# Whole fp32 sums in the second chunk of a graph layer, and GRU products with h from f16 halves

## The edit

All 16 pieces of the second chunk (slots 16 to 31) are whole; before, these were the pieces at slots 16 to 19, 30 and 31. The products of the three hidden weights with h become three f16 products each, of high and low halves. ScalarE makes the high half of the turned h in a second activation and VectorE the low half; the weights are split once. Scales are moved into the weights of r and z and into the activations. From the second chunk on h is turned at the last slot of the chunk's sum instead of two slots earlier. Chunk 0 gets its own step table. The argument and value of the candidate share a buffer, as do r and the kept part.

```diff
-WHOLE, FIRST_WHOLE = 2, 4
+WHOLE, FIRST_SPLIT = 2, 2 * NPC
-HALVES_ORDER = (2, 3, 4, 5, 6, 0, 1, 7)
-LOW_HALVES_AT = {16: 2, 18: 3, 20: 4, 22: 5, 24: 6, 25: 0, 26: 1, 27: 7}
+LOW_HALVES_AT = {16: 0, 18: 1, 20: 2, 22: 3, 24: 4, 25: 5, 26: 6, 27: 7}
+FIRST_STEP = {
+    "h turned": -3, "hT": -2, "sums taken": -3, "msg product": 2, "msgT": 1, "r, z and hn products": 3, "r, z and hn": 2, "reset part": 4, "in product": 4, "candidate's argument": 5, "candidate": 7, "kept part": 7, "gru turned": 8, "residual": 7, "centred": 9, "norms": 11, "invert": 11, "h1": 12, "keys turned": 14, "keys high": 12, "keys low": 12, "norms kept": 11, "h low": -2,
+}
 STEP = {
-    "h turned": -3, "hT": -2, ... "r, z and hn": 4, "in product": 4, ... "norms kept": 11,
+    "h turned": -1, "hT": 0, ... "r, z and hn": 4, "in product": 5, ... "norms kept": 9, "h low": 0,
 LAST_STEP = {
-    "h turned": -6, "hT": -5, "h products": -3,
+    "h turned": -6, "hT": -6, "h products": -3, ... "h low": -5,
...
         def whole(n):
-        return n < NPC + FIRST_WHOLE or n % NPC >= NPC - WHOLE
+        return n < FIRST_SPLIT or n % NPC >= NPC - WHOLE
...
             if g >= 2:
                 act.wait_ge(s_g, g - 1)
-            nc.scalar.activation(hT[:, g % 2, :], GA, ACT.Copy, scale=1.0 / W_SCALE).then_inc(s_hT, 1)
+            nc.scalar.activation(hT[:, g % 2, :], GA, ACT.Copy, scale=1.0 / A_SCALE).then_inc(s_hT, 1)
+            if g:
+                act.wait_ge(s_zps, g)
+            nc.scalar.activation(hT_hi[:, :], GA, ACT.Copy, scale=1.0 / A_SCALE).then_inc(s_hTh, 1)
+        def split_weights():
+            act.wait_ge(s_w, 16)
+            nc.scalar.activation(wT[:, 1:3, :], wT[:, 1:3, :], ACT.Copy, scale=G_SCALE).then_inc(s_ws, 1)
+            nc.scalar.activation(wh_hi[:, :, :], wT[:, 4:7, :], ACT.Copy, scale=H_SCALE).then_inc(s_wh, 1)
...
+        def low_of_h(g):
+            dve.wait_ge(s_hT, g + 1)
+            dve.wait_ge(s_hTh, g + 1)
+            if g:
+                dve.wait_ge(s_zps, g)
+            nc.vector.tensor_tensor(hT_lo[:, :], hT[:, g % 2, :], hT_hi[:, :], ALU.subtract).then_inc(s_hTl, 1)
...
+        def product_of_h(dst, w, stop):
+            pe.wait_ge(s_ws, 1)
+            pe.wait_ge(s_wh, 2)
+            nc.tensor.matmul(dst, lhsT=wh_hi[:, w - 4, :], rhs=hT_hi[:, :], start=True, stop=False, skip_group_check=True)
+            nc.tensor.matmul(dst, lhsT=wh_lo[:, w - 4, :], rhs=hT_hi[:, :], start=False, stop=False, skip_group_check=True)
+            return nc.tensor.matmul(dst, lhsT=wh_hi[:, w - 4, :], rhs=hT_lo[:, :], start=False, stop=stop,
+                                    skip_group_check=True)
...
         def gates(g):
-            h = hT[:, g % 2, :]
-            pe.wait_ge(s_hT, g + 1)
+            pe.wait_ge(s_hTl, g + 1)
             if g:
                 pe.wait_ge(s_x1, g)
-            product(GC, 4, h, stop=False)
+            product_of_h(GC, 4, stop=False)
             pe.wait_ge(s_msg, g + 1)
             product(GC, 1, msgT[:, :], start=False).then_inc(s_rps, 1)
-            product(GB, 6, h).then_inc(s_hnps, 1)
-            product(GA, 5, h, stop=False)
+            product_of_h(GB, 6, stop=True).then_inc(s_hnps, 1)
+            product_of_h(GA, 5, stop=False)
             product(GA, 2, msgT[:, :], start=False).then_inc(s_zps, 1)
```

More of the change, by code:

```diff
@@ L33 @@
 L_SCALE = H_SCALE * Q_SCALE
+G_SCALE = H_SCALE * H_SCALE
 NORM_INV_MAX = 0.7071
+FIRST_STEP = {
+    "h turned": -3, "hT": -2, "sums taken": -3, "msg product": 2, "msgT": 1, "r, z and hn products": 3, "r, z and hn": 2, "reset part": 4, "in product": 4, "candidate's argument": 5, "candidate": 7, "kept part": 7, "gru turned": 8, "residual": 7, "centred": 9, "norms": 11, "invert": 11, "h1": 12, "keys turned": 14, "keys high": 12, "keys low": 12, "norms kept": 11, "h low": -2,
+}
 STEP = {
[L37 to L40, removed]
+    "h turned": -1, "hT": 0, "sums taken": -3, "msg product": 2, "msgT": 1, "r, z and hn products": 3, "r, z and hn": 4, "reset part": 4, "in product": 5, "candidate's argument": 5, "candidate": 7, "kept part": 7, "gru turned": 8, "residual": 8, "centred": 9, "norms": 11, "invert": 11, "h1": 12, "keys turned": 14, "keys high": 12, "keys low": 12, "norms kept": 9, "h low": 0,
 }
 LAST_STEP = {
-    "h turned": -6, "hT": -5, "h products": -3, "hn": -2, "sums taken": 0, "msg product": 0, "msgT": 0,
-    "message products": 1, "r and z": 1, "reset part": 1, "candidate's argument": 1, "candidate": 2, "kept part": 2,
-    "gru turned": 4, "residual": 3, "centred": 4, "norms": 4, "centred turned": 7, "last keys": 5, "invert": 5, "h1": 6,
+    "h turned": -6, "hT": -6, "h products": -3, "hn": -2, "sums taken": 0, "msg product": 0, "msgT": 0, "message products": 1, "r and z": 1, "reset part": 1, "candidate's argument": 1, "candidate": 2, "kept part": 2, "gru turned": 4, "residual": 3, "centred": 4, "norms": 4, "centred turned": 7, "last keys": 5, "invert": 5, "h1": 6, "h low": -5,
 }
 LAG = 2
+WEIGHTS_AT = NPC - 1
 SPACING = 3
@@ L54, with steps @@
 TAIL_WEIGH = (-1, 1, 2, 4, 5, 6, 10, 11, 12, 13, 14)
+def steps(g):
+    return FIRST_STEP if g == 0 else STEP
 def tile_slots():
@@ L61, in tile_slots @@
     for t in range(TAIL):
-        s = max(s + SPACING, NPC * (t // R + 1) + STEP["keys turned"] + LAG)
+        s = max(s + SPACING, NPC * (t // R + 1) + steps(t // R)["keys turned"] + LAG)
         slots.append(s)
@@ L108, in build_program @@
     wT = sb("wT", [P, 7, D])
+    wh_hi = sb("wh_hi", [P, 3, D], f16)
+    wh_lo = sb("wh_lo", [P, 3, D], f16)
     bias = sb("bias", [P, 7])
@@ L128, in build_program @@
     hT = sb("hT", [P, 2, CH])
+    hT_hi = sb("hT_hi", [P, CH], f16)
+    hT_lo = sb("hT_lo", [P, CH], f16)
     msgT = sb("msgT", [P, CH])
@@ L133, in build_program @@
     tT = sb("tT", [P, CH])
-    nT = sb("nT", [P, CH])
-    dT = sb("dT", [P, CH])
+    nT = tT
+    dT = rT
     x1_own = sb("x1_own", [P, R, D])
@@ L193, in build_program @@
     s_hT = sem("hT_ready")
+    s_ws = sem("weights_scaled")
+    s_wh = sem("h_weights_split")
+    s_hTh = sem("hT_hi_ready")
+    s_hTl = sem("hT_lo_ready")
     s_aggT = sem("aggT_ready")
@@ L250, in build_program @@
     MASK_SLOT = [SLOT[R * g] - MASK_LEAD for g in range(NCH - 1)] + [NPIECE]
-    AT = {step: {NPC * (g + 1) + STEP[step]: g for g in range(NCH - 1)} for step in STEP}
+    AT = {step: {NPC * (g + 1) + steps(g)[step]: g for g in range(NCH - 1)} for step in STEP}
     LAST_AT = {NPIECE + slot: [step for step in LAST_STEP if LAST_STEP[step] == slot] for slot in LAST_STEP.values()}
@@ L422, in gates @@
                 act.wait_ge(s_g, g)
-            nc.scalar.activation(rT[:, :], GC, ACT.Tanh, bias=b_half[:, 0:1], scale=0.5).then_inc(s_r, 1)
+            nc.scalar.activation(rT[:, :], GC, ACT.Tanh, bias=b_half[:, 0:1], scale=0.5 / G_SCALE).then_inc(s_r, 1)
             act.wait_ge(s_hnps, g + 1)
-            nc.scalar.activation(qn[:, :], GB, ACT.Identity, bias=b_half[:, 2:3], scale=0.5).then_inc(s_qn, 1)
+            nc.scalar.activation(qn[:, :], GB, ACT.Identity, bias=b_half[:, 2:3], scale=0.5 / G_SCALE).then_inc(s_qn, 1)
             act.wait_ge(s_zps, g + 1)
-            nc.scalar.activation(zT[:, :], GA, ACT.Tanh, bias=b_half[:, 1:2], scale=0.5).then_inc(s_z, 1)
+            nc.scalar.activation(zT[:, :], GA, ACT.Tanh, bias=b_half[:, 1:2], scale=0.5 / G_SCALE).then_inc(s_z, 1)
         def last_hn():
@@ L431, in last_hn @@
             act.wait_ge(s_g, NCH - 1)
-            nc.scalar.activation(qn[:, :], AGG[0], ACT.Identity, bias=b_half[:, 2:3], scale=0.5).then_inc(s_qn, 1)
+            nc.scalar.activation(qn[:, :], AGG[0], ACT.Identity, bias=b_half[:, 2:3], scale=0.5 / G_SCALE).then_inc(s_qn, 1)
         def last_r_and_z():
             act.wait_ge(s_rps, NCH)
-            nc.scalar.activation(rT[:, :], GC, ACT.Tanh, bias=b_half[:, 0:1], scale=0.5).then_inc(s_r, 1)
+            nc.scalar.activation(rT[:, :], GC, ACT.Tanh, bias=b_half[:, 0:1], scale=0.5 / G_SCALE).then_inc(s_r, 1)
             act.wait_ge(s_zps, NCH)
-            nc.scalar.activation(zT[:, :], GA, ACT.Tanh, bias=b_half[:, 1:2], scale=0.5).then_inc(s_z, 1)
+            nc.scalar.activation(zT[:, :], GA, ACT.Tanh, bias=b_half[:, 1:2], scale=0.5 / G_SCALE).then_inc(s_z, 1)
         def last_keys():
@@ L471, in h1_values @@
             if g == 0:
-                act.wait_ge(s_h0lo, NCH)
+                act.wait_ge(s_h0lo, 1)
             if g >= NCH - (H * WHOLE + R - 1) // R:
@@ L498, in _ @@
             h0_whole(m)
-        for g in HALVES_ORDER:
+        for g in range(NCH):
             h0_high(g)
@@ L505, in _ @@
                 sums(AT["sums taken"][s])
+            if s == WEIGHTS_AT:
+                split_weights()
             if s in AT["hT"]:
@@ L607, in h0_low @@
         def h0_low(g):
-            dve.wait_ge(s_h0hi, HALVES_ORDER.index(g) + 1)
+            dve.wait_ge(s_h0hi, g + 1)
             nc.vector.scalar_tensor_tensor(out=h0_lo[:, nodes(g), :], in0=h0[:, nodes(g), :], scalar=1.0 / A_SCALE,
```

(37 more changed lines are left out.)

## What the kernel has to compute

```python
h = maximum(layernorm(x), 0)
agg = adj @ h                                  # 4096 x 4096 @ 4096 x 128
msg = relu(agg @ W_msg.T + b_msg)
r = sigmoid(msg @ Wi_r.T + h @ Wh_r.T + b)     # z likewise
n = tanh(msg @ Wi_n.T + b_in + r * (h @ Wh_n.T + b_hn))
x = x + (1 - z) * n + z * h
h = maximum(layernorm(x), 0)
cos = beta * (h @ h.T) / (norm @ norm.T + 1e-7)
x = x + softmax(cos + (1 - adj) * -1e9) @ h
```

## Baseline

| what | value |
|---|---|
| median of 3 runs | 337.47 us (337.28 to 339.4) |
| profiled execution, its own time | 339.16 us |
| its span on the slowest core (core 3) | 337.3 us |
| spans of cores 0 to 7 | 330.0, 335.7, 330.3, 337.3, 334.7, 331.0, 334.5, 330.3 us |
| mean granted clock of TensorE, core 3 | 0.974 |
| TensorE matmul, busy | 302.8 us (90%) |
| VectorE, busy | 265.5 us (79%) |
| ScalarE, busy | 202.8 us (60%) |
| chain that ended last | TensorE 60%, DMA 15%, VectorE 11%, issue 6%, ScalarE 5% |

### Profiler output for the unedited kernel

One profiled execution on the slowest core, in us unless ns is written; L12 is line 12 of the kernel. 1 busy time (PEld: TensorE's weight loads), 2 busy tenths in 40 slices (PEclk: granted clock), 3 DMA queues, 4 the chain that ended last, 5 costly groups with the idle time before them and its releaser, 6 DMA issues.

```text
span 337.3 us, 5105 instructions; the slowest of 8 cores (330.0 to 337.3 us)
## 1 busy us (share of the span) xinstructions
PE 302.8 (90%) x1269; PEld 156.2 (46%) x1269; DVE 265.5 (79%) x579; ACT 202.8 (60%) x360; POOL 0.8 (0%) x7
## 2 busy tenths in 40 slices
PE   0759999859799999999999999999989999999881
PEld 0224444324344564465546554564445644534651
DVE  3377998997879879797988698779788798767772
ACT  1134914734789458856895678657586688355460
POOL 0000000000000000000000000000000000000000
PEclk9969999998799999999999999999999999999997
DMA  5999899973099738983699359992998389700000
GB/s 117 275 319 336 296 281 319 321 264 125 21 312 287 275 126 239 311 322 126 204 277 360 159 155 305 302 344 71 299 318 326 127 251 315 306 3 0 1 3 35
DMA packets 10976, 74.49 MB, mean 221 GB/s; under 512 B 1472, under 2 KB 1472, under 8 KB 2240
## 3 DMA queue, kind: packets, MB, share of 16 engines
q1 hardware_dynamic: 10656, 74.13, 67.7%
q10 hardware_dynamic: 288, 0.00, 0.0%
HBM read 73.86 MB, written 0.26 MB: 220 GB/s over the span
## 4 chain that ended last, share of the span: by engine, by line
PE 60%; DMA 15%; DVE 11%; issue 6%; ACT 5%; DVEq 1%; SPq 0%; ACTq 0%
PE ps L894 17%; DMA adj_ring<-adj_t 11%; PE ps L916 10%; PE ps L910 7%; PE ps L912 7%; PE ps L911 7%; PE ps L1031 6%; DMA xs<-x_nodes 4%; PE ps L881 3%; DVE split_lo L621 2%; PE ps L1026 1%; PE ps L1024 1%; PE ps L1025 1%; DVE stats L689 1%; ACT h_then_values_and_ones L480 1%
## 5 line engine op out<-in xcount | busy, mean ns | idle before, releaser
L621 DVE SCALAR_TENSOR_TENSOR split_lo<-adj_ring,split_hi 128x1024 f16<-128x1024 f32 x94 | 112.8, 1221 | 19.7 <-ACT split_hi L397 15.7
L397 ACT ACTIVATE split_hi<-adj_ring 128x1024 f16<-128x1024 f32 x94 | 96.2, 1049 | 19.8 <-DMA adj_ring<-adj_t 16.1
L910 PE MATMUL ps<-split_hi,h_hi 128*128 128x512 f16 x188 | 71.9, 382 | 0.0
L912 PE MATMUL ps<-split_hi,h_lo 128*128 128x512 f16 x188 | 71.8, 382 | 0.0
L911 PE MATMUL ps<-split_lo,h_hi 128*128 128x512 f16 x188 | 71.8, 382 | 0.0
L894 PE MATMUL ps<-adj_ring,h_then_values_and_ones 128*128 128x512 f32 x104 | 48.8, 607 | 0.0
L894 PE MATMUL ps<-mask_ring,h_then_values_and_ones 128*128 128x512 f32 x32 | 19.5, 780 | 14.8 <-ACT h_then_values_and_ones L387 14.8
L912 PEld LDWEIGHTS ps<-split_hi,h_lo 128*128 128x128 f16 x188 | 18.5, 98 | 22.6 <-issue 0.8
L910 PEld LDWEIGHTS ps<-split_hi,h_hi 128*128 128x128 f16 x188 | 18.6, 99 | 22.3 <-issue 6.2
L911 PEld LDWEIGHTS ps<-split_lo,h_hi 128*128 128x128 f16 x188 | 18.5, 99 | 21.7 <-issue 5.2
L894 PEld LDWEIGHTS ps<-adj_ring,h_then_values_and_ones 128*128 128x128 f32 x104 | 19.2, 196 | 18.7 <-issue 18.7
(11 more groups left out here) (122 smaller groups left out, 346.5 us busy)
## 6 DMA issues: line engine op xcount, KB each, us to landing
adj_ring<-adj_t SPq DMA_DIRECT2D x60, 1024.0 KB, 8.5
mask_ring<-adj_t SPq DMA_DIRECT2D x8, 1024.0 KB, 13.5
xs<-x_nodes SPq DMA_DIRECT2D x2, 512.0 KB, 13.8
xs<-x_nodes SPq DMA_DIRECT2D x1, 768.0 KB, 17.2
wT<-weights_t SPq DMA_DIRECT2D x1, 448.0 KB, 8.1
xs<-x_nodes SPq DMA_DIRECT2D x1, 256.0 KB, 3.2
out_nodes<-own_max_in_two SPq DMA_DIRECT2D x1, 256.0 KB, 2.0
bias<-biases ACTq DMA_DIRECT2D x1, 3.5 KB, 3.4
```

What stands on the lines that cost most here:

```text
L397: nc.scalar.activation(split_hi[:, splits(n) % SPLIT, :, :], piece(n), ACT.Copy, scale=A_SCALE).then_inc(s_hi, 1)
L621: nc.vector.scalar_tensor_tensor(out=split_lo[:, slot, :, :], in0=piece(n), scalar=A_SCALE, in1=split_hi[:, slot, :, :], op0=ALU.mult, op1 ...
L910: nc.tensor.matmul(AGG[c % 2], lhsT=h0_hi[:, j, :], rhs=hi, start=j == 0, stop=False)
L912: last = nc.tensor.matmul(AGG[c % 2], lhsT=h0_lo[:, j, :], rhs=hi, start=False, stop=j == NT - 1)
```

## Timing with the edit

New time over old: 0.9876, so faster.

The changed kernel takes 334.93 us against 338.35 us for the kernel before on the same chip (medians of 9 runs each): a ratio of 0.9876, with a 95% interval from 0.9855 to 0.9898. It is faster by 1.2%, about 4.2 us by the ratio. The forecast was 328 us, with a range down to 323.5 and up to 333. The profiled execution took 335.08 us; its slowest core, core 2, has a span of 332.4 us.

A forecast was written before the change was run, and what follows sets the result against it. The prediction took TensorE as the bound, plus, in chunk 1, the engines feeding it. From 337.4 us it subtracted 5.8 (chunk 1) and 4.5 (products with h) and added 1 for new waits: about 328 us, range 323.5 to 333.

The forecast's parts named there:

- The second chunk: Chunk 1, all pieces whole: 43.3 us falls to 37.5 us, a saving of 5.8 us.
- the 2 us allowed for: Waiting in chunk 1 on the chain from the turned GRU to the keys, added to 35.5 us of work.
- The faster cores: Four cores at 330 to 331 us lose less in chunk 1, gain mostly 4.5 us, end near 326.
- The products with h: Seven other chunks: three products each fall from 0.86 to 0.645 us, saving 0.65 us a chunk, 4.5 us in all.
- The allowance for new waits: 1 us taken back from the summed savings for new waits, no place in the kernel named.
- a danger only for the gate products: Late-turned h's halves delay gate products: 2 us waits in six chunks, about 340 us; slower by over 1% given 0.04.
- The slower cores: Expected to gain more than the four fast cores, which lose less in chunk 1.

The follow-up runs named there:

- second look: The changed kernel, unaltered, measured once more on the chip of the spare-instructions run: 332.40 us, ratio 0.9875 to the kernel before.

## Review

### Why the prediction was right in one part and wrong in the sum

**The main cause of the outcome.** Making the second chunk whole, with the step table for chunk 0 that goes with it, gives the entire measured gain: alone it took 332.33 us against 336.31 for the kernel before (ratio 0.9863), where the full change has 0.9876. The halves of h and the later turn add nothing that shows in the time (alone 337.06 us against 336.31), although they take TensorE's time away. In each later chunk TensorE was nearly level with a chain over VectorE and ScalarE, from the GRU through the norms to the keys (the new node values, which TensorE turns, that is transposes, for the attention). What TensorE saved ahead of the keys it then waited there for, in part because a gap of 0.35 us had come into VectorE's part of that chain; and the turn (transpose) of h, 0.44 us of work, was moved behind this wait, where it costs its full time.

**The second chunk: right.** The prediction said that TensorE would have more work there but no longer be held up by the engines that also make the splits, and put the saving at 5.8 us. From the first product of the one chunk's GRU (the message product) to that of the next it was 6.5 us (43.0 to 36.5 on average over the cores). TensorE's waits on the GRU's chain fell from 7.3 to 0.8 us on the slowest core. On the slowest core TensorE was busy for 19.20 us of 70 to 90 us, at a granted clock of 1.00, after 14.24 us at 0.86. Over the whole chunk the clock was 1.00 after 0.92; how much of the gain is the clock's and how much the waits' was not separated. Two smaller points were off: the chunk took 36.7 us where its work was put at 35.5 us, so that 1.2 us were lost in it and not the 2 us allowed for. The faster cores, which were to lose less in this chunk and gain little, gained 6.4 us there, as much as the slower ones (6.6). They ended at 322 to 325 us, not near 326.

**The products with h: the step that failed.** The prediction counted 4.5 us in full, because TensorE's longest wait from 92 to 310 us was 1.2 us. The products did get shorter by 0.215 us each. But an engine without waits in the trace has not been shown to be alone on the path: it may be level with another chain. The trace before had a sign of it: on each of the four slower cores TensorE waited once or twice, 0.8 to 1.2 us in all from 100 to 305 us, for just the values that the keys are made of. On core 0 the kernel before turned the keys 27.47 us after the message product; ScalarE had finished the values only about 0.5 us before that, and a turn that waits for them starts 0.25 us after they are done. The change took 1.09 us out of that stretch and the keys' turn came 0.52 us earlier. In the last full chunks the sum comes out as 0.54 us gained ahead of the keys and 0.47 us lost behind them: 34.97 us for 35.04. From the second to the eighth message product the faster cores took 207.1 us (206.4 in a second look) after 206.8.

Three runs show that this wait, and the turn of h behind it, are the cause. With the turn of h alone moved back ahead of the keys, the work unchanged, the kernel took 331.21 us (ratio 0.9825), and the last full chunks took 34.55 us instead of 34.97. So 0.49 us of the forecast 0.65 us per chunk come through once the turn stands ahead of the keys. The halves of h, which load ScalarE and VectorE just as much in that run, are therefore not the cause. With the keys turned one slot later it took 330.34 us (0.9821), and the stretch on the slower cores fell from 212.4 us to 206.7. With ten tiny instructions added on VectorE, which moved a gap of 0.35 us out of the chain in these chunks, it took 330.83 us (0.9813), and they took 34.62 us. The three were not combined. Intervals of these ratios overlap with the changed kernel's, so that their size rests on the chunk times in the traces.

**The allowance for new waits: mis-sized.** The prediction took back 1 us. TensorE's waits ahead of the keys came to 2.7 us on a faster core and 6.1 us on the slowest. It took the later turn of h as a danger only for the gate products, which were not delayed: they start 2.15 us after the message product in both kernels. What it missed is that the turn left the stretch ahead of the keys, where it had cost nothing that mattered, for the one behind them.

**The slower cores.** The prediction expected the slow cores to gain most. They gained in the second chunk and lost again in the rest: 209.4 us before, 212.4 us (210.6 in a second look) after. Over all executions the slower four's spans averaged 333.3 to 333.5 us before, and 330.6 changed (328.4 in the second look); with the second chunk whole alone they averaged 329.1 us, so for the cores that set the time the rest of the change gave nothing that shows. For the faster four it gave something: 329.6 to 330.3 us before, 325.1 with the second chunk alone, 322.8 and 322.4 changed. ScalarE takes its splits and the GRU's gates in one order, so that a late load delays the gates. ScalarE's timeline in the changed kernel, core 1, behind a message product at 125.01 us:

```profile
128.63 1.04 ACT L409 ACTIVATE split_hi<-adj_ring 128x1024 f16<-128x1024 f32 x1
130.89 1.06 ACT L409 ACTIVATE split_hi<-adj_ring 128x1024 f16<-128x1024 f32 x1 [1.21 <-DMA adj_ring<-adj_t]
131.85 0.67 ACT L444 ACTIVATE rT<-ps,b_half 128x512 f32<-128x512 f32 x1
```

The gate comes at 6.84 us behind the message product instead of 5.25, and that chunk takes 36.2 us instead of 35.0. In the kernel before, on core 3, a gate at 6.44 us cost 0.1 us (a chunk of 35.14 us for 35.04), because the keys' turn came later there and most of the lateness fitted in ahead of it. At nearly the same lateness, with the gate at 6.59 us on core 3 of the changed kernel and at 6.58 us on core 1 of the kernel before, the chunks took 35.90 and 35.28 us. That the lost slack matters here is shown by the run with the keys a slot later, in which the slower cores came down from 212.4 to 206.7 us. How much of the 1 to 3 us that the slower cores lost is due to it, and how much differs by itself from one execution to the next, stays open.

### What to carry to other kernels

A bottleneck engine with hardly a wait in the trace may be level with a chain over other engines: before counting its saved time, take the time between the chain's two ends on that engine, compare it with when the other engines deliver, and count no more than the difference. Moving work of the bottleneck engine is not free of effect: ahead of such a wait it costs nothing, behind it it costs in full. When a change has several parts, running each part alone shows which one brings the gain.

### What the runs showed of the hardware that was not expected

**A gap that hangs on the place in the instruction stream.** In the changed kernel VectorE steps 0.62 to 0.64 us instead of 0.27 us at one small instruction of the norms' inversion in four chunks, and 0.46, 0.46 and 0.39 us in three others, on all eight cores alike and again in a second look on another chip. Counted among all of VectorE's entries in the trace, those that only wait for a semaphore included (the first is number 0), these steps stand at 316, 443, 571, 700, 827, 955 and 1083: 127 to 129 apart. The kernel before has three, of 0.41 to 0.46 us, at 828, 956 and 1084. With ten 128x1 instructions and their twenty waits ahead in the stream the inversions have one left, at 1212, and a step of the same kind has moved to the statistics, at 571. So in these kernels the gap comes back about every 128 entries. A chunk's work on VectorE is about as long, so that the gap meets nearly the same step chunk after chunk. The Trainium skill, page "Runtime: NRT & Kernel Launch", section "Instruction fetch mechanics", says that instructions are fetched in blocks while the engine runs and that crossing a block is mostly hidden. No run here shows whether these gaps are such crossings.

**One slow core in each pair.** In all nine executions of the changed kernel each of the pairs (0, 1), (2, 3), (4, 5) and (6, 7) has one core at 321 to 326 us and the other at 328 to 336 us. Which of the two it is changes from one execution to the next. The two differ by 7.8 us on average (6.0 in the second look), in the kernel before on another chip by 3.6, and with the keys turned a slot later, on that same chip, by 3.5. In the profiled one the median load of the adjacency matrix took 7.1 to 8.0 us to land on the faster cores and 8.5 to 9.3 us on the slower. The Trainium skill, page "HBM Reference", section "Specifications (TRN2)", says that the two cores of a pair share the bandwidth of one memory domain. The pairing in these runs agrees; what decides which core falls behind was not tried.
